# Window attention on eight cores: the shuffle of the folded values issued in two parts, and the load of later tokens behind a wait on the transposes

## The diff under test

The shuffle of one step is issued in two parts: the four heads whose high and low parts are ready first, after the first of the two subtractions, then the other two after the second. So the six DMAs also go in another order. The load of step j+6 now waits, from j = 1, until the transposes of TensorE's round j are done.

```diff
-            def spread_values(n):
+            def spread_values(n, part):
 
                 k = n % 3
-                sp.wait_ge(v_fv, 2 * n + 2)
+                sp.wait_ge(v_fv, 2 * n + part + 1)
                 if n >= 3:
                     sp.wait_ge(p_av, n - 2)
-                for slot, h in enumerate(KEY_SLOTS):
+                for h in VALUE_SLOTS[0:4] if part == 0 else VALUE_SLOTS[4:6]:
+                    slot = KEY_SLOTS.index(h)
                     sp.dma_start(vw[k][NK * slot:NK * slot + NK],
                                  folded_v[n % 2][:, VALUE_SLOTS.index(h)]).then_inc(s_vw[k], 16)
...
             for j in range(STEPS + 3):
                 if inside(j):
-                    spread_values(j)
+                    spread_values(j, 0)
+                    spread_values(j, 1)
                 if inside(j - 3):
                     store(j - 3)
                 if inside(j + AHEAD):
+
+                    if j:
+                        sp.wait_ge(p_t, j)
                     load(j + AHEAD)
```

## What the kernel has to compute

```python
def reference(x, Wq, bq, Wk, bk, Wv, bv, Wo, bo, rel_table):     # x: (4, 256, 256, 192) f32
    g = _gn(x)                                   # group norm, 32 groups of 6 channels, over the image
    g = roll(g, (-4, -4)); xw = windows of 8x8   # 64 queries in a window
    xd = max over 2x2 of xw                      # 16 keys in a window
    q, k, v = xw @ Wq + bq, xd @ Wk + bk, xd @ Wv + bv           # 6 heads of 32
    attn = (q * 32**-0.5) @ k.T + bias           # (6, windows, 64, 16), shift mask -> -inf
    out = softmax(attn) @ v
    return x + roll(windows back of (out @ Wo + bo), (4, 4))
```

## Baseline

| | |
|---|---|
| median of 3 runs | 646.77 us |
| the profiled execution's own time | 644.49 us |
| its span, slowest core (core 7) | 642.6 us |
| spans of the 8 cores | 626.0 to 642.6 us |
| mean granted TensorE clock, by core | 0.972 to 0.983 |
| PE busy | 441.9 us (69%) |
| DVE busy | 492.3 us (77%) |
| ACT busy | 276.2 us (43%) |
| POOL busy | 315.0 us (49%) |
| chain that ended last | PE 66%, DMA 18%, DVE 9%, issue 3% |
| shuffle, vw<-folded_v | x384, 96 KB each, 3.6 us from issue to landing |
| load, x_buf<-x | x64, 384 KB each, 6.1 us |
| store, y<-x_buf | x64, 384 KB each, 4.3 us |

### Its profile

One profiled execution on the slowest core, in us unless ns is written; L12 is line 12 of the kernel. 1 busy time (PEld: TensorE's weight loads), 2 busy tenths in 40 slices (PEclk: granted clock), 3 DMA queues, 4 the chain that ended last, 5 costly groups with the idle time before them and its releaser, 6 DMA issues.

```text
span 642.6 us, 25016 instructions; the slowest of 8 cores (626.0 to 642.6 us)
## 1 busy us (share of the span) xinstructions
PE 441.9 (69%) x10476; PEld 356.8 (56%) x10476; DVE 492.3 (77%) x862; ACT 276.2 (43%) x514; POOL 315.0 (49%) x618
## 2 busy tenths in 40 slices
PE   0000000000468998998999999989999999989994
PEld 0000000000256886876888878878788877768874
DVE  2679987778736886885888888878888878848764
ACT  0000000000037664664666656656666566546651
POOL 6000000000277775765676776766767767655610
PEclk9999999999969999997999999999999999979996
DMA  8999999999107787886798887797777979786664
GB/s 241 324 348 343 334 342 341 345 338 339 50 1 160 197 199 183 214 207 162 189 219 217 213 221 193 205 224 182 208 211 201 227 195 212 169 205 154 174 160 138
DMA packets 81875, 141.04 MB, mean 219 GB/s; under 512 B 9570, under 2 KB 58980, under 8 KB 75620
## 3 DMA queue, kind: packets, MB, share of 16 engines
q1 hardware_dynamic: 80640, 138.45, 77.6%
q10 hardware_dynamic: 1124, 1.01, 0.6%
HBM read 76.50 MB, written 25.17 MB: 158 GB/s over the span
## 4 chain that ended last, share of the span: by engine, by line
PE 66%; DMA 18%; DVE 9%; issue 3%; POOL 1%; ACT 1%; SPq 1%; DVEq 0%; POOLq 0%
PE ps L565 62%; DMA stat_x<-stat_source 18%; DVE stats L387 5%; PE ps L670 4%; DVE part L391 1%; DVE folded_v L421 1%; SPq L200 1%; DVE x_buf L463 1%; ACT folded_v L531 1%; ACT folded_k L520 0%; POOL z_b L269 0%; DVE pl L457 0%; POOL pooled_b L269 0%; POOL z_a L269 0%; POOL pooled_a L269 0%
## 5 line engine op out<-in xcount | busy, mean ns | idle before, releaser
L520 ACT ACTIVATE folded_k<-ps 128x1536 f32<-128x1536 f32 x64 | 92.9, 1452 | 135.9 <-PE ps L565 135.9
L387 DVE BATCH_NORM_STATS2 stats<-stat_x 128x6 f32<-128x512 f32 x192 | 117.3, 676 | 33.8 <-DMA stat_x<-stat_source 33.6
L421 DVE TENSOR_TENSOR folded_v<-ps,folded_v 128x768 f16<-128x768 f32 (+1 forms) x128 | 91.0, 752 | 26.1 <-ACT folded_v L531 26.1
L507 ACT ACTIVATE kh_a<-pooled_a 128x128 f16<-128x128 f32 x64 | 19.9, 311 | 172.7 <-POOL pooled_b L269 172.7
L565 PE MATMUL ps<-ph,vw 96*128 96x64 f16 (+1 forms) x2048 | 90.5, 198 | 2.8 <-DVE pl L457 1.7
L531 ACT ACTIVATE folded_v<-ps 128x768 f16<-128x768 f32 (+1 forms) x128 | 76.3, 648 | 32.6 <-PE ps L565 32.6
L565 PEld LDWEIGHTS ps<-ph,vw 96*128 96x128 f16 (+1 forms) x2048 | 75.8, 106 | 25.0 <-issue 23.0
L565 PE MATMUL ps<-pl,vw 96*128 96x64 f16 (+1 forms) x1024 | 84.7, 196 | 0.0
L565 PE MATMUL ps<-part,same_group 128*128 128x1 f32 x2 | 0.6, 362 | 119.9 <-DVE part L391 119.9
L269 POOL TENSOR_SCALAR pooled_a<-pooled,rstd,shift 128x128 f32<-128x128 f32 x64 | 29.0, 453 | 107.1 <-DVE pooled L433 107.1
L313 POOL TENSOR_TENSOR rstd<-spread,power 128x2 f32<-128x2 f32 x1 | 0.7, 720 | 155.8 <-DVE spread L403 155.8
(11 more groups left out here) (104 smaller groups left out, 1110.6 us busy)
## 6 DMA issues: line engine op xcount, KB each, us to landing
stat_x<-stat_source SPq DMA_DIRECT2D x48, 1024.0 KB, 22.0
vw<-folded_v SPq DMA_DIRECT2D x384, 96.0 KB, 3.6
x_buf<-x SPq DMA_DIRECT2D x64, 384.0 KB, 6.1
y<-x_buf SPq DMA_DIRECT2D x64, 384.0 KB, 4.3
wkv<-Wkv ACTq DMA_DIRECT2D x1, 384.0 KB, 13.0
wq<-Wqt ACTq DMA_DIRECT2D x1, 256.0 KB, 16.5
wo<-Wo ACTq DMA_DIRECT2D x1, 192.0 KB, 8.1
out_bias<-out_bias_hl ACTq DMA_DIRECT2D x8, 0.4 KB, 6.5
```

Of the source, the lines that this page charges most:

```text
L387: last = nc.vector.bn_stats(stats[:, i * (CHUNK // BN) + b, :], stat_x[k][:, BN * b:BN * b + BN])
L421: nc.vector.tensor_tensor(t[:, heads, 1], view, t[:, heads, 0], ALU.subtract).then_inc(v_fv, 1)
L507: nc.scalar.activation(kh_a[k][:], pooled_a[k][:], ACT.Copy)
L520: nc.scalar.activation(folded_k[n % 2][:].rearrange("p h s (w n) -> p (h s) w n", n=NK), acc(P_X, HEADS * PX).rearrange("p (s n w) -> p s ...
```

## On the chip

Change in run time: +1.1%.

The changed kernel takes 649.68 us (median of 20 runs) against 643.42 us for the kernel before (20 runs beside it): 6.3 us more. The ratio is 1.011, with an interval of 1.0077 to 1.0144, so it is slower by a little over 1%. (The two medians of before, 646.77 and 643.42 us, are 3 runs and 20.) The ratio goes by fast runs alone; it leaves out slow ones such as that of 673.51 us, in which four cores had a mean granted clock of 0.87 to 0.88.

A forecast was written before the change was run, and what follows sets the result against it. The prediction took TensorE to bound the steps, with no computing engine seen waiting for a DMA. Its terms summed to 0 us on the path, so it forecast 646 us, range 640 to 651.

The forecast's parts named there:

- No computing engine there is seen waiting for a DMA: In the steps, the chain of waits is TensorE alone, 6.5 us a step, 64 steps some 420 of 642.6 us.
- Sum on the path: 0 us: In the steps, neither the earlier shuffle nor the load's new wait was to change the time: 0 us in sum.
- The change removes no work: In the steps, the change was to leave the work as it was and add one wait, on the DMA issuer.
- the shuffle starts only near 0.1 us earlier: Shuffle start: 0.7 us earlier at most after the first subtraction, but held by an older step's attention, so near 0.1 us.
- The new wait of the load rarely holds: On the DMA issuer, the load already leaves 2.3 us after the transposes that it is to wait for.
- The strongest way to the other side: TensorE's stalls as fetches competing with DMA traffic, hit by the earlier shuffle: an eighth more, 646.8 + 7.1 = 654 us.
- a row of 56.9 us: TensorE's weight loads standing with no releaser shown, 56.9 us in pieces up to 3.0 us.
- Slower by over 1%: Whole kernel: one of three outcomes, chance 0.07, beside 0.86 for within 1% and 0.07 for faster by over 1%.

## Afterwards

### Why the prediction missed

The forecast was 646 us and no change; the result is slower by 1.1% (1.0077 to 1.0144). That 649.68 us lies inside the stated range of 640 to 651 is no merit of the argument: the range was drawn as wide as single runs of before scatter, and from a median of 646.77 us that 20 runs put at 643.42. **The main cause is the order of the six shuffle transfers.** Each writes a group of 16 partitions of `vw`, numbered 0 to 5. With the new order alone (0, 2, 4, 1, 5, 3), one wait and no split, the kernel took 1.0169 (1.01 to 1.0238) of the time before; with the change complete but the transfers ordered as 0, 1, 2, 4 and 3, 5 it took 1.0008 (0.9965 to 1.0051).

- That TensorE bounds the steps, and that "No computing engine there is seen waiting for a DMA": right, and it stayed so. But it was read as putting the transfers off the path, and that step failed. "Sum on the path: 0 us" counted only waits on semaphores. TensorE also waits for its own instructions, which come by DMA too, on a queue of their own, and a trace names no releaser for that wait: 81 of 83 stalls over 0.5 us of the changed kernel end 1.2 to 1.9 us behind a packet of that queue. With the loads from step 10 on cut from 384 to 8 KB, the kernel before fell from 648.63 to 635.7 us (one run), and its stalls over 0.5 us from 8.6 to 3.3 us a core. With an order that slows the packets most (1, 3, 0, 2, 5, 4) it took 1.0314 of the time before, with 21.1 us of such stalls.
- "The change removes no work": true of bytes, not of DMA time. The order of the heads was in the diff, and the prediction passed over it. In the changed kernel the first two transfers write partitions 0 to 15 and 32 to 47; a shuffle packet took 63.9 instead of 56.7 ns, and the share of the DMA engines' time that SyncE's transfers hold in the steps rose from 77.1% to 82.7% with the same bytes.
- That the shuffle starts only near 0.1 us earlier, since the attention of an older step ends just before VectorE's next operation starts: wrong. That operation, L463, stands behind the two subtractions on VectorE, so its start says when VectorE was free. The attention had ended 0.36 us before the end of even the first subtraction (median of steps 10 to 59, all cores). So the first issue came 0.44 us before the end of the second subtraction, where before it came 0.03 us behind it. It cost nothing: with the early start and the harmless order the time is that of before.
- "The new wait of the load rarely holds": right. It held 4 times in the steps of the slowest core (8.4 us in all, of the issuer and not of TensorE), and alone it gave 0.9995 (0.9956 to 1.0034).
- The strongest way to the other side was told as instruction fetches that compete with DMA traffic, set off by the earlier start of the shuffle, 654 us. That the long stalls end with a fetch is borne out by the packets above. Its trigger was the wrong one (the early start with a harmless order gave 1.0008), and its price came from a row of 56.9 us that is mostly short pieces: 46.9 us of it remain with the light loads. Slower by over 1% had a chance of 0.07, too low for a kernel whose transfers hold the DMA engines for 77% of the steps.

What stays open: from the fourth to the last transposes a core lost 3.7 us in the mean in the two profiled executions, and the stalls over 0.5 us grew by 3.0 us. But with the load's wait alone, at the time of before, they were 2.5 us above before too, so that in the changed kernel itself the way from slow packets to lost time is argued; in the kernel with two such pairs in a row a core lost 19.5 us over the same stretch, and 12.5 of them are these stalls. Some 6 more, an estimate, lie in 12.3 us more at the lower of TensorE's two clock levels (1.2 GHz), which follows such stalls; in the changed kernel that time did not grow (7.7 us a core, 7.8 before). The runs' medians differ by 6.3 us; they are those of the slowest of eight cores. And the fetch packet's own record does not show the delay: it took 1.33 us in the mean before, 1.36 in the changed kernel and 1.45 with the light loads, where the stalls were fewest. Where the fetch is held up was not found.

### What to carry to other kernels

A transfer that nobody waits for is not free where the DMA engines are busy: with about 77% of their time taken, slower packets for the same bytes came back as TensorE stalls that no semaphore explains. When a diff changes the order of small transfers into SBUF, look at which partitions follow each other, and keep such pairs from being neighbours in the queue as here cost time: partitions 0 to 15 with 32 to 47, and 16 to 31 with 48 to 63. And when you take one row's start for the end of another engine's work, check first that it did not merely stand behind others on its own engine.

### What the runs showed of the hardware

- Six transfers of 96 KB, each into 16 partitions, cost 55 to 57 ns per 768-byte packet when none of two in a row write partitions 0 to 15 and 32 to 47, or 16 to 31 and 48 to 63; 64 to 65 ns with one such pair and 73 ns with two: about 8 ns, 14%, for each pair. Partitions 32 to 47 and 64 to 79, and 48 to 63 and 80 to 95, in a row cost nothing.
- TensorE resumed about 1.4 us behind the end of a 16 KB packet of its instruction queue in nearly all of its stalls over 0.5 us (81 of 83 in the changed kernel). The longest was 5.0 us, with the new order alone.
- TensorE's clock fell behind such stalls: in the kernel with two pairs 34 of 37 stretches at 1.2 GHz begin within 2.3 us of the end of one, and hold 20.1 us a core against 7.8 before.
- The issuer's time for six transfers was 4.2 to 4.4 us in the mean in every order, so it gave no sign of the slower packets.
